# Transposing the rows of A for the second graph product on VectorE instead of TensorE

**Trace summary.** How to read it: one execution, slowest core, us unless ns; L and a number is a source line. 1 busy time by engine, 2 the same in 40 slices (tenths; PEclk the granted TensorE clock), 3 DMA queues, 4 the chain that set the end, 5 groups by cost and what they waited for, 6 DMA issues and landing times.

```text
span 939.2 us, 12061 instructions
## 1 busy us (share of the span) xinstructions
PE 908.8 (97%) x4406; PEld 757.9 (81%) x4406; DVE 439.2 (47%) x921; ACT 244.8 (26%) x543; POOL 17.3 (2%) x28
## 2 busy tenths in 40 slices
PE   2879999999999999999999999999999999999997
PEld 2778888888888888888888888888888888888886
DVE  6685333345534444444454544444443444444442
ACT  0684222243222122222122122122222222222222
POOL 0110000000000000000000000000000000000000
PEclk9999999999999999999999999999999999999999
DMA  9930003000313233332110211112120111112200
GB/s 356 422 129 1 1 0 134 0 0 0 112 68 132 90 114 134 134 112 93 75 35 1 89 68 68 45 68 68 68 68 23 67 67 67 45 67 68 68 23 23
DMA packets 21106, 75.17 MB, mean 80 GB/s; under 512 B 3024, under 2 KB 3024, under 8 KB 14928
## 3 DMA queue, kind: packets, MB, share of 16 engines
q1 hardware_dynamic: 21072, 74.72, 22.1%
HBM read 66.33 MB, written 8.39 MB: 80 GB/s over the span
## 4 chain that ended last, share of the span: by engine, by line
PE 94%; DMA 3%; SPq 2%; ACT 1%; DVE 0%; issue 0%; DVEq 0%; ACTq 0%
PE bank L217 28%; PE bank L219 28%; PE bank L218 28%; PE bank L385 3%; PE bank L478 3%; DMA S<-in_adj 3%; SPq L227 2%; PE bank L308 1%; PE bank L319 1%; PE bank L397 1%; ACT S L568 0%; SPq L229 0%; PE bank L327 0%; PE bank L328 0%; DVE G_lo L811 0%
## 5 line engine op out<-in xcount | busy, mean ns | idle before, releaser
L559 ACT ACTIVATE ring_hi<-bank 128x512 fp32r<-128x512 f32 x128 | 74.9, 598 | 394.6 <-PE bank L385 160.3
L737 DVE TENSOR_TENSOR ring_lo<-bank,ring_hi 128x512 fp32r<-128x512 f32 x128 | 86.9, 689 | 180.6 <-ACT ring_hi L559 180.6
L217 PE MATMUL bank<-U,ring_hi 128*128 128x512 f32 x256 | 105.6, 412 | 0.0
L217 PE MATMUL bank<-G_hi,ring_hi 128*128 128x512 f32 x256 | 100.3, 392 | 4.8 <-DVE G_lo L811 4.8
L217 PE MATMUL bank<-V,ring_hi 128*128 128x512 f32 x256 | 102.8, 402 | 0.0
L217 PE MATMUL bank<-HT,q_T 128*128 128x512 f32 x256 | 101.0, 395 | 0.0
L219 PE MATMUL bank<-U,ring_lo 128*128 128x512 f32 x256 | 100.6, 393 | 0.0
L218 PE MATMUL bank<-G_lo,ring_hi 128*128 128x512 f32 x256 | 100.3, 392 | 0.0
L219 PE MATMUL bank<-G_hi,ring_lo 128*128 128x512 f32 x256 | 100.2, 391 | 0.0
L219 PE MATMUL bank<-V,ring_lo 128*128 128x512 f32 x256 | 100.1, 391 | 0.0
L218 PE MATMUL bank<-U,ring_hi 128*128 128x512 f32 x256 | 100.1, 391 | 0.0
(11 more groups left out here) (127 smaller groups left out, 1321.1 us busy)
## 6 DMA issues: line engine op xcount, KB each, us to landing
S<-in_adj SPq DMA_DIRECT2D x16, 1024.0 KB, 20.9
A_row<-in_adj SPq DMA_DIRECT2D x16, 1024.0 KB, 5.3
adj_row<-in_adj SPq DMA_DIRECT2D x15, 1024.0 KB, 4.8
H<-in_x SPq DMA_DIRECT2D x4, 1024.0 KB, 13.8
x_in<-in_x SPq DMA_DIRECT2D x16, 256.0 KB, 5.5
x_scratch<-x_out SPq DMA_DIRECT2D x16, 256.0 KB, 5.6
x_in<-x_scratch SPq DMA_DIRECT2D x16, 256.0 KB, 2.7
x<-x_out SPq DMA_DIRECT2D x16, 256.0 KB, 2.0
```

The source lines that it names most:

```text
L217: nc.tensor.matmul(pe_out, hi_l, hi_r, start=first, stop=False)
L559: nc.scalar.activation(ring_hi[q % 2][:, :, :], TB[q % 2][:, :].rearrange("p (k n) -> p k n", k=QT), ACT.Copy).then_inc(hi_ready, 1)
L737: nc.vector.tensor_tensor(ring_lo[q % 2][:, :, :], TB[q % 2][:, :].rearrange("p (k n) -> p k n", k=QT), ring_hi[q % 2][:, :, :].bitcast(f3 ...
```

**Starting point.**

| What | Value |
|---|---|
| time, median of 3 runs | 941.38 us (940.41 to 942.13) |
| span of the profiled execution | 939.2 us |
| TensorE busy | 908.8 us, 97% of the span |
| VectorE, ScalarE busy | 439.2 us (47%), 244.8 us (26%) |
| stretch 327 to 353 us, in the second graph product | TensorE 26.00 us, VectorE 12.19 us, ScalarE 5.63 us, granted clock 1.00, DMA share 0.34 |
| transposes of A's rows | 256 of 272 ns, first at 252.0 us, last at 461.9 us |
| consecutive matmuls of 512 columns in a chunk | start 0.23 us apart |
| DMA packets | 21,106 for 75.17 MB |

**Task.**

```
h  = max(layernorm(x), 0)                    # x is 2048 x 512
A  = adj                                     # 2048 x 2048, fp32
An = dinv * ((A + A.T) / 2 + I) * dinv       # dinv = rowsum ** -0.5
x  = x + A @ (An @ h)                        # An @ h: first graph product; A @ (...): second
h  = max(layernorm(x), 0)
q, k, v = h @ Wq.T + bq, h @ Wk.T + bk, h @ Wv.T + bv
z  = (q @ k.T) / sqrt(512) * A;  z = where(z == 0, -10000, z)
x  = x + max(softmax(z) @ v, 0)
```

**Change tried.** TensorE no longer transposes A's rows. Each load of a row block (1 MB) is cut into four, one for each group of 32 partitions, and each moves runs of 32 values (128 bytes) from the memory, so that the 32x32 block at row group g and column group b of every 128x128 block lands on partitions 32b to 32b + 31. VectorE then transposes 32x32 blocks within their 32 partitions (`a_blocks`, 128x512 values at a time) into `A_T`, and ScalarE and VectorE make the high and low parts from there instead of from PSUM. VectorE's order of work in a block changes: it transposes two chunks ahead, and the first chunk of block m + 1 stands before the low part of the last chunk of block m.

```diff
-    A_row = at("A_row", [P, 2, N], f32, REG_G)
+
+
+    A_blk = at("A_blk", [P, 2, N], f32, REG_G)
+    A_T = [at(f"A_T{b}", [P, QT, P], f32, REG_G + 60 * KB + 2 * KB * b) for b in range(2)]
...
-                sp.dma_start(A_row[:, j, :], adj[ds(m * P, P), :]).then_inc(arow_in[j], 16)
+                for b in range(4):
+                    sp.dma_start(A_blk[32 * b:32 * b + 32, j, :].rearrange("i (c g k) -> i c g k", c=NT, g=4),
+                                 adj[ds(m * P, P), :].rearrange("(g i) (c b k) -> b i c g k", g=4, b=4, k=32)[b])\
+                        .then_inc(arow_in[j], 16)
...
-                    sp.wait_ge(blocks_T, NQ * m + NQ)
+                    sp.wait_ge(at_ready, NQ * m + NQ)
                     rows_in(m + 2, j)
                     x1_store(m, j)
...
-            def transposes(q, j):
-                for k in range(QT):
-                    last = nc.tensor.transpose(TB[q % 2][:, k * P:(k + 1) * P],
-                                               A_row[:, j, (QT * q + k) * P:(QT * q + k + 1) * P], ident[:, :])
-                last.then_inc(blocks_T, 1)
...
                 for q in range(NQ):
-                    if q < NQ - 1:
-                        transposes(q + 1, j)
-                    elif not isinstance(m, int) or m < NT - 1:
-
-                        pe.wait_ge(arow_in[1 - j], arrived(m, j))
-                        transposes(0, 1 - j)
                     if q == 2 and (not isinstance(m, int) or m >= 1):
                         transpose_h(m - 1, 1 - j)
...
             pe.wait_ge(wsmall_ready, DT + 2)
-            pe.wait_ge(arow_in[0], 16)
-            transposes(0, 0)
             m_product(3)
...
+            def a_hi(m, q):
+
+                act.wait_ge(at_ready, NQ * m + q + 1)
+                act.wait_ge(ring_used, NQ * m + RING2 + q - 1)
+                nc.scalar.activation(ring_hi[q % 2][:, :, :], A_T[q % 2][:, :, :], ACT.Copy).then_inc(hi_ready, 1)
...
                 for q in range(1, NQ):
-                    t_hi(m, RING2, q)
+                    a_hi(m, q)
                 if not isinstance(m, int) or m >= 1:
                     h_hi(m - 1, 1 - j)
                 if not isinstance(m, int) or m < NT - 1:
-                    t_hi(m + 1, RING2, 0)
+                    a_hi(m + 1, 0)
...
+            def a_blocks(m, q, j):
+
+                n = NQ * m + q
+                if q == 0:
+                    dve.wait_ge(arow_in[j], 64 * (m // 2 + 1) if isinstance(m, int) else 32 * (m - j) + 64)
+                if not isinstance(m, int) or n >= 2:
+                    dve.wait_ge(hi_ready, n + RING2 - 1)
+                    dve.wait_ge(lo_ready, n + RING2 - 1)
+                nc.vector.transpose(A_T[q % 2][:, :, :].rearrange("p c i -> p (c i)"),
+                                    A_blk[:, j, q * QT * P:(q + 1) * QT * P]).then_inc(at_ready, 1)
+
+            def a_lo(m, q):
+
+                dve.wait_ge(hi_ready, NQ * m + RING2 + q + 1)
+                nc.vector.tensor_tensor(ring_lo[q % 2][:, :, :], A_T[q % 2][:, :, :], ring_hi[q % 2][:, :, :].bitcast(f32),
+                                        ALU.subtract).then_inc(lo_ready, 1)
...
                 later = not isinstance(m, int) or m >= 1
-                t_lo(m, RING2, 1)
+                more = not isinstance(m, int) or m < NT - 1
+                a_blocks(m, 2, j)
+                a_lo(m, 1)
                 if later:
                     stats1(m - 1, 1 - j)
-                t_lo(m, RING2, 2)
+                a_blocks(m, 3, j)
+                a_lo(m, 2)
                 if later:
                     norm1(m - 1, 1 - j)
-                t_lo(m, RING2, 3)
+                if more:
+                    a_blocks(m + 1, 0, 1 - j)
+                a_lo(m, 3)
                 if later:
                     h_lo(m - 1, 1 - j)
-                if not isinstance(m, int) or m < NT - 1:
-                    t_lo(m + 1, RING2, 0)
+                if more:
+                    a_blocks(m + 1, 1, 1 - j)
+                    a_lo(m + 1, 0)
...
             for a in range(DT):
                 dve.wait_ge(wprod_hi, a + 1)
                 nc.vector.scalar_tensor_tensor(M_w[:, 1, a, :], Z[a][:, :], SCALE, M_w[:, 0, a, :].bitcast(f32),
                                                ALU.mult, ALU.subtract).then_inc(wprod_lo, 1)
+                if a == DT - 3:
+                    a_blocks(0, 0, 0)
                 if a == DT - 2:
-                    t_lo(0, RING2, 0)
+                    a_blocks(0, 1, 0)
+                    a_lo(0, 0)
...
```

More of the change, by code:

```diff
@@ L165, in build @@
         hi_ready, lo_ready, ring_used = sem("hi_ready"), sem("lo_ready"), sem("ring_used")
-        blocks_T = sem("blocks_T")
+        blocks_T, at_ready = sem("blocks_T"), sem("at_ready")
         u_hi_ready, u_ready = sem("u_hi_ready"), sem("u_ready")
@@ L419, in phase2 @@
                     last.then_inc(ring_used, 1)
-            def arrived(m, j):
-                return 16 * ((m + 1) // 2 + 1) if isinstance(m, int) else 8 * (m - j) + 16 * j + 16
             pe.wait_ge(wsmall_ready, DT + 2)
-            pe.wait_ge(arow_in[0], 16)
-            transposes(0, 0)
             m_product(3)
@@ L553, in s_hi_01 @@
                                      ACT.Copy).then_inc(hi_ready, 1)
+            def a_hi(m, q):
+                act.wait_ge(at_ready, NQ * m + q + 1)
+                act.wait_ge(ring_used, NQ * m + RING2 + q - 1)
+                nc.scalar.activation(ring_hi[q % 2][:, :, :], A_T[q % 2][:, :, :], ACT.Copy).then_inc(hi_ready, 1)
             def t_hi(m, ring0, q):
-                act.wait_ge(blocks_T, NQ * m + ring0 - RING2 + q + 1)
+                act.wait_ge(blocks_T, NQ * m + ring0 - RING3 + q + 1)
                 act.wait_ge(ring_used, NQ * m + ring0 + q - 1)
@@ L650, in _ @@
                 if a == DT - 2:
-                    t_hi(0, RING2, 0)
+                    a_hi(0, 0)
             for a in range(DT):
@@ L1011, in score @@
                     if not isinstance(t, int) or t >= 2:
-                        dve.wait_ge(blocks_T, NQ * t + RING3 - RING2 - NQ)
+                        dve.wait_ge(blocks_T, NQ * t - NQ)
                 s = prob[j][:, n * D:(n + 1) * D]
```

**Forecast.** The prediction took TensorE as today's bound (13.2 us a block), replaced after the change by a 19.1 us loop through the load: 14 x (19.1 - 13.2) = +83 us, start and end about cancelling, giving 1020 us, range 965 to 1100.

**Outcome.** Change in run time: +5.6%.

The changed kernel takes 993.51 us (991.66 to 996.32) against 940.92 us: ratio 1.0557, 95% interval 1.0535 to 1.0578, 52.6 us slower. The profiled execution's span is 993.0 us against 939.2 us.

The account below looks back on a forecast made before the run.

Parts of the forecast that it names:

- The saving: TensorE in the second graph product: removing 64 groups of four transposes, 0.36 us each, offers at most 23 us.
- The loop through the load: Second product, each block: block end to issue 3.0 us, load, VectorE 1.4 us, twelve matmuls 2.7 us; 7.1 us plus load.
- The load's time: Row load of A in short runs: 2.8 us fixed plus 9.2 us for 512 runs an engine, 12.0 us.
- the price of a run: DMA engines in the row load: about 14 ns for a 4-byte element, estimated 18 ns for a 128-byte run.
- the 2.8 us that the prediction took as fixed: Old row load: landed in 5.3 us, of which 2.5 us is 1 MB at 416 GB/s, leaving 2.8 us fixed.
- The sum: Second product: loop of 19.1 us a block against 13.2 us, over 14 waiting blocks, +83 us.
- the twelve matmuls: TensorE at the end of the loop, after VectorE's transpose and subtraction: twelve matmuls take 2.7 us.
- The other side: Row load: a run costs only its bytes, load near 5.3 us, loop 12.4 us, kernel 928 us; chance of faster 0.09.

**Why the prediction held in direction and range, and which terms were off.**

**The main cause.** The kernel became 52.6 us slower because the load of a block's rows, cut into four transfers with runs of 128 bytes, lands 9.0 us after its first issue (mean of 14) instead of 5.3 us, and is issued as late as before, about 2.5 us into a block (3.0 before). VectorE waits for it before it makes the low half of TensorE's next operands, so TensorE stood idle 3.9 us in the block read closely and 56.4 us in all. With the same short runs issued almost a block earlier, and nothing else changed, the kernel took 911.6 us, 3.1% less than before the change. VectorE's 64 transposes (0.71 us each, 45.3 us in all) cost nothing there. And with only the short runs put into the kernel before, TensorE still transposing, it took 975.8 us, 34.2 us more.

**The account.** The span grew by 53.8 us. TensorE was spared 30.3 us of work (908.8 to 878.5 us busy with the early load). Its busy time then rose again by 28.0 us (906.5 - 878.5): 5.3 us come with the 14 stops themselves, as the kernel with four transfers of long runs shows at full clock (883.8 - 878.5), and 22.7 us with the low clock. Idle time grew by 56.1 us (30.4 to 86.5): -30.3 + 28.0 + 56.1 = 53.8.

**The saving** was put at 23 us, 0.36 us for each group of four transposes. It was 30.3 us, 0.47 us a group. The mis-sizing is in where the gap was read: up to the start of the first matmul behind the transposes, though the one after that also starts late (0.31 us instead of 0.23). That gives 0.44 us a group.

**The loop through the load** was named right: block end, x1 out of PSUM, load, VectorE's transpose and subtraction, last chunk, block end. The chain of waits after the change shows these pieces in this order. Putting VectorE's transpose of the next block behind the running block's last subtraction took the kernel to 945.2 us, so that early place in VectorE's order is worth 48.3 us of the late load's cost. It is a condition of the damage, not the root: with the early load the order is unchanged and free.

**The load's time** was the term that was mis-sized: 12.0 us predicted, 9.0 us measured. The step behind it that was off is the price of a run, 18 ns, raised from 14 ns (itself taken from 4-byte elements) with no row behind the rise. Full DMA engines moved 159 GB/s, 13.0 ns a run; for 512 runs on each engine that is 6.7 us, and 9.5 us with the 2.8 us that the prediction took as fixed. The prediction also had no term for four issues in a row: with four transfers of long runs the last went out 1.6 us behind the first and the span was 22.1 us longer than with one such transfer (942.8 against 920.7 us). In the changed kernel the last goes out 3.6 us behind the first in the block read closely.

The Trainium skill, DMA: Bandwidth & Descriptors, section Why small descriptors are slow (HBM only), gives a fixed overhead of about 3 cycles a packet; by its arithmetic (4 beats and 3 cycles at 850 MHz) a run would take an estimated 8.2 ns. The trace agrees in kind (a run took 13.0 ns, where 128 bytes at the 416 GB/s of whole rows would take 4.9 ns on one of 16 engines), and not in size: 13.0 ns decides.

**The clock** was missing from the prediction. After the wait of 3.9 us the matmuls started 0.43 us apart instead of 0.23 for about 3 us, with the granted clock at 0.50, that is 1.2 GHz. Over the kernel this was the 22.7 us above, two fifths of what the change cost. The Trainium skill, TensorE: Matmul & The Clock Gate, Part 1, names these two levels for its clock gate, and says that an idle TensorE is set back to the lower one; the windows at 0.50 and 1.00 agree.

**The sum.** Predicted 19.1 us a block, measured 17.4: 9.0 us of load, 1.5 from its landing to TensorE's start, 4.4 for the twelve matmuls, 2.5 to the next issue. The load was 3.0 us too long in the prediction. The twelve matmuls were put at 2.7 us and took 4.4, nearly all of the difference at the low clock (with four long loads at full clock they took 2.9). The two errors partly cancel, which is luck: with the right load and still no low clock the loop would have given 7.1 + 9.0 = 16.1 us a block and 14 x (16.1 - 13.2) = 41 us more, 982 us; with the low clock and the load still at 12.0 us, about 1.5 us a block more than predicted. The range (965 to 1100) did not need that luck: 982 us lies in it too, and so does the 989 us that 13.0 ns a run gives in the prediction's own sum (2.8 + 6.7 + 7.1 = 16.6 us a block).

**The other side**, 928 us if short runs cost only their bytes, did not come: they cost about 2.6 times that (159 against 416 GB/s). Its mechanism was sound, though: with one transfer of whole rows and VectorE's transposes the kernel took 922.5 us, 12.1 us a block, near the 12.4 us that the loop gives with the old load.

**Not settled.** Issues of transfers with 2,048 short runs held SyncE's queue for a median of 1.2 to 1.3 us, against 0.33 us with long runs, with 32 partitions or 128 in each transfer. Two things may be in that: the making of the entries, and the full DMA engines pushing back. The first of each four took 0.58 to 0.72 us in the changed kernel, in the block read closely with the DMA engines idle, and the other three 0.96 to 3.06 us, while the DMA engines filled up. That fits both parts being there, but no run parted them.

**What to carry to other kernels.**

When work is moved from the busiest engine onto a load's layout, count the load's runs and its transfers, and follow the load to the first instruction that waits for it. Short runs in four transfers cost 71 us here against one transfer of whole rows (993.5 against 922.5 us), and issuing the same load almost a block earlier got all of it back (911.6 us). On an in-order engine, put nothing the running block needs behind an instruction that waits for the next block's data. Where TensorE stalls in every block, look at the granted clock behind the stall and add what it costs: 1.6 us a block here.

**What the runs showed of the hardware.**

- A run of 128 bytes from memory took 13.0 ns on each of 16 full DMA engines (159 GB/s); runs of whole rows moved at 416 GB/s.
- An issue of 2,048 such runs took 0.6 to 3.1 us on SyncE's queue, median 1.28 us; one of 32 rows of 8 KB took 0.33 us. All four in a row, with their landing, took 9.0 us with short runs (mean; 8.7 in the block read closely), 6.9 us with long ones, and one transfer of the whole 5.3 us.
- VectorE's transpose of 32x32 blocks took 0.71 us for 128x512 fp32 values, about as long as a subtraction of that size (0.66 us).
- TensorE's waits of 3.6 to 5.3 us were followed by matmuls at 1.2 GHz in all 14 blocks of the changed kernel, at a cost of 22.7 us. With four long loads none of 14 waits of 1.9 to 2.6 us was, in the profiled execution. In the kernel before with short runs three of 14 waits were (2.14, 1.92 and 1.84 us), and one of 2.10 us was not. The length of the one wait does not decide it, and what does was not tried.
- Fourteen stops of TensorE added 5.3 us to its busy time at full clock (883.8 us with four long loads against 878.5 us with the early load).
